# A decoder layer on eight cores: C spread by two DMAs through memory, gate weight loaded within the scans, keys' work earlier

**Profile.** One profiled execution on the slowest core, in us unless ns is written; L12 is line 12 of the kernel. 1 busy time (PEld: TensorE's weight loads), 2 busy tenths in 40 slices (PEclk: granted clock), 3 DMA queues, 4 the chain that ended last, 5 costly groups with the idle time before them and its releaser, 6 DMA issues.

```text
span 174.4 us, 3136 instructions; the slowest of 8 cores (172.7 to 174.4 us)
## 1 busy us (share of the span) xinstructions
PE 144.2 (83%) x837; PEld 111.4 (64%) x837; DVE 113.0 (65%) x214; ACT 91.1 (52%) x251; POOL 87.1 (50%) x95
## 2 busy tenths in 40 slices
PE   0199877995997499799999999995998797999850
PEld 0198776983885188557776887351678645888730
DVE  0008645869999989974999971459886452454452
ACT  1115546769997459965774600128667633144701
POOL 7914039932488799999799990222447000000000
PEclk9999999999699969999999999999699999999998
DMA  4799999999300200000000000399999900000001
GB/s 108 220 308 332 291 310 320 285 351 219 89 0 0 60 6 2 0 4 0 0 0 0 4 2 0 112 309 319 277 338 249 359 2 4 0 0 0 0 0 60
DMA packets 6752, 21.53 MB, mean 123 GB/s; under 512 B 3248, under 2 KB 3504, under 8 KB 5840
## 3 DMA queue, kind: packets, MB, share of 16 engines
q1 hardware_dynamic: 5152, 10.23, 20.5%
q0 software_dynamic: 864, 11.01, 20.0%
q10 hardware_dynamic: 720, 0.09, 0.4%
HBM read 21.07 MB, written 0.26 MB: 122 GB/s over the span
## 4 chain that ended last, share of the span: by engine, by line
PE 67%; DVE 13%; issue 6%; ACT 6%; DMA 4%; POOL 2%; DVEq 0%; SPq 0%; ACTq 0%; POOLq 0%
PE bank L1059 9%; PE bank L1276 8%; PE bank L1034 7%; PE bank L973 4%; PE bank L1068 4%; PE bank L1126 4%; PE bank L1230 4%; DMA win<-in_w_in 4%; DVE state L744 3%; PE bank L1014 3%; PE bank L1297 3%; PE bank L993 3%; PE bank L1216 3%; PE bank L1208 3%; PE bank L1258 2%
## 5 line engine op out<-in xcount | busy, mean ns | idle before, releaser
L368 POOL TENSOR_TENSOR prod<-state,c_all 128x512 f32<-128x512 f32 x31 | 40.4, 1318 | 11.3 <-DVE state L744 11.3
L497 ACT ACTIVATE decay<-dt,neg_a 128x126 f32<-128x126 f32 x128 | 39.0, 388 | 7.5 <-DVE state L744 6.9
L744 DVE TENSOR_TENSOR_SCAN state<-decay,bank 128x512 f32<-128x512 f32 x32 | 37.9, 1207 | 2.6 <-PE bank L1034 2.3
L1059 PEld LDWEIGHTS bank<-prod,ident 128*128 128x128 f32 x168 | 21.5, 200 | 1.8 <-issue 1.5
L1059 PE MATMUL bank<-prod,ident 128*128 128x128 f32 x168 | 22.5, 283 | 0.0
L1034 PE MATMUL bank<-diag_hi,du_t 128*128 128x512 f32 x32 | 16.9, 528 | 4.4 <-DVE state L744 3.0
L973 PE MATMUL bank<-xt,win 128*128 128x128 f32 x64 | 10.0, 326 | 7.9 <-DMA win<-in_w_in 7.9
L665 DVE SCALAR_TENSOR_TENSOR xs<-bank,cw,xs 128x126 f32<-128x126 f32 (+2 forms) x24 | 6.9, 341 | 14.0 <-ACT xs L440 13.4
L375 POOL TENSOR_TENSOR prod<-prod 128x512 f32<-128x512 f32 x11 | 14.3, 1296 | 1.6
L973 PEld LDWEIGHTS bank<-xt,win 128*128 128x128 f32 x64 | 9.6, 239 | 7.9 <-issue 7.9
L1034 PE MATMUL bank<-diag_lo,du_t 128*128 128x512 f32 x32 | 13.1, 409 | 0.0
(11 more groups left out here) (167 smaller groups left out, 294.9 us busy)
## 6 DMA issues: line engine op xcount, KB each, us to landing
win<-in_w_in SPq DMA_DIRECT2D x8, 512.0 KB, 11.6
gw<-in_gate_w POOLq DMA_DIRECT2D x2, 1792.0 KB, 17.9
uw<-in_up_w POOLq DMA_DIRECT2D x2, 1792.0 KB, 13.7
dw<-in_down_w POOLq DMA_DIRECT2D x2, 1792.0 KB, 21.2
wout<-in_w_out SPq DMA_DIRECT2D x1, 2048.0 KB, 16.6
gs_bc<-in_gate_s SPq DMA_DIRECT2D x1, 896.0 KB, 15.6
c<-in_ctx SPq DMA_DIRECT2D x4, 128.0 KB, 3.7
xt<-in_x_t SPq DMA_DIRECT2D x1, 256.0 KB, 3.1
```

Of the source, the lines that this page charges most:

```text
L368: pool.tensor_tensor(prod[:, q % PRING, :, b * L:(b + 1) * L], state[:, u % SRING, :, :], c_all[:, h * GH:(h + 1) * GH, b * L:(b + 1) * L] ...
L497: ins = act.activation(decay[:, q % DRING, :, n, 1:L], dt[:, d, :].rearrange("p (b l) -> p b l", b=BC)[:, :, 1:L], ACT.Exp, scale=neg_a[:, ...
L744: dve.tensor_tensor_scan(state[:, u % SRING, :, :].rearrange("p n l -> p (n l)"), decay[:, q % DRING, b, :, :].rearrange("p n l -> p (n l) ...
L1059: mm = pe.matmul(to, ident[:, :], prod[:, q % PRING, n, :], start=False, stop=(h == NH - 1 and n == left - 1))
```

**Timings so far.**

| what | value |
|---|---|
| median of 3 runs | 176.88 us |
| fastest of them | 176.85 us |
| profiled execution | 175.91 us |
| its span, slowest core | 174.4 us |
| PE busy | 144.2 us (83%) |
| DVE busy | 113.0 us (65%) |
| ACT busy | 91.1 us (52%) |
| POOL busy | 87.1 us (50%) |
| chain that ended last: PE, DVE, ACT, DMA | 67%, 13%, 6%, 4% |

**Reference program.**

```python
# x: (16, 64, 512); state-space layer with D_IN = 1024, N = 16, R = 32
x, gate = split(hidden @ W_in.T)
x = silu(conv(x))                          # 4 taps
ts, Bm, Cm = (rms_forward(v) for v in split(x @ W_x.T, [R, N, N]))
dt = softplus(ts @ W_dt.T + b_dt);  A = -exp(A_log)
def step(state, inp):                      # over the 64 tokens
    state = state * exp(dt_t[..., None] * A) + (dt_t * u_t)[..., None] * B_t[:, None, :]
    y = einsum('bdn,bn->bd', state, C_t)
    return (state, y)
y = (ys + x * D) * silu(gate)
x = layernorm(x_in + y @ W_out.T)
x = layernorm(x + linear_attention(x, ctx))   # 8 heads, keys and values from ctx
x = layernorm(x + ffn(x))                     # gate, up and down weights, FF = 1792
```

**Modification.** C is transposed once on TensorE (16 rows of 128 tokens), copied out by ScalarE and stored to a tensor in memory outside; ScalarE waits for the store ahead of its first copy of du_t and then issues a load that spreads the 8 KB to all 128 partitions (1 MB). The 32 matmuls and four copies are gone, and GpSimd's products wait for the load once. The gate weight of the last stage (3.5 MB) is loaded by GpSimd at step 8 of the scans, no longer after the last projection weight. `KEY_STEP` goes from 5 to 4 for the first sequence and from 19 to 16 for the second.

```diff
-READY_STEP, KEY_STEP = {0: 3, 1: 11}, {0: 5, 1: 19}
+READY_STEP, KEY_STEP = {0: 3, 1: 11}, {0: 4, 1: 16}
@@ constants
+        c_rows = nc.dram_tensor("c_rows", (NS, P), F32, kind="Internal").ap()
@@ GpSimd
-            need(pool, f"win{2 * PAIRS - 1}")
-            load_ffn("gw", gw, gate_w)
-                if u < NH * BC:
-                    pool.wait_ge(cbc_done, NG // NH * (h + 1))
+                if u == 0:
+                    need(pool, "c_all")
                 if s == 2 * NH * BC:
+                    load_ffn("gw", gw, gate_w)
                     pool.wait_ge(gate_full, 2)
                     pool.memset(wq_pad[:, :, :], 0.0).then_inc(pad_done, 1)
@@ ScalarE
             act.activation(tst[0:RK, :], prep_ps[0:RK, 0:P], ACT.Copy).then_inc(tst_done, 1)
+            act.wait_ge(c_t_full, 1)
+            act.activation(c_t[:, :], drive_ps[0][0:NS, 0:P], ACT.Copy).then_inc(c_t_done, 1)
+            act.wait_ge(c_t_done, 1)
+            act.dma_start(c_rows, c_t[:, :]).then_inc(c_row, 16)
             decays(0)
+            act.wait_ge(c_row, 16)
+            load("c_all", c_all[:, :, :], c_rows.partition_broadcast(P))
             du_by_token(0)
@@ VectorE
+            dve.tensor_scalar(c_nrm[:, :], held[:, RK + NS:64], rms[:, 2:3], None, ALU.mult).then_inc(c_done, 1)
             dve.tensor_scalar(b_nrm[:, :], held[:, RK:RK + NS], rms[:, 1:2], None, ALU.mult).then_inc(b_done, 1)
-            dve.tensor_scalar(c_nrm[:, :], held[:, RK + NS:64], rms[:, 2:3], None, ALU.mult).then_inc(c_done, 1)
             dt_times_x(0)
-            copy_c(0)
             du_low(0)
-            copy_c(1)
             scan(0)
             dt_times_x(1)
             scan(1)
-            copy_c(2)
-            copy_c(3)
             du_low(1)
@@ TensorE
+            pe.wait_ge(c_done, 1)
+            pe.transpose(drive_ps[0][0:NS, 0:P], c_nrm[:, :], ident[:, :]).then_inc(c_t_full, 1)
             pe.wait_ge(b_done, 1)
             project_dt(1)
-            c_for_all(0)
-            c_for_all(1)
             project_gate(3)
             du_by_token(0)
             for u in range(len(drive_ps) - 1):
                 drive(u)
             project_gate(4)
             project_gate(5)
-            c_for_all(2)
-            c_for_all(3)
             drive(len(drive_ps) - 1)
```

More of the change, by code:

```diff
@@ L97, in decoder @@
         drive_ps, sum_ps, att_ps, prep_ps = [bank[0], bank[1], bank[3]], [bank[2], bank[4]], bank[5:7], bank[7]
-        c_ps, out_ps, down_ps = sum_ps, prep_ps, bank[4]
+        out_ps, down_ps = prep_ps, bank[4]
         ident, ones = sb("ident", [P, P]), sb("ones", [P, P])
@@ L151, in decoder @@
         ssm_out, sq, rms = lb("ssm_out", [P, 64]), lb("sq", [P, 64]), lb("rms", [P, 3])
-        tsn, tst = lb("tsn", [P, RK]), lb("tst", [P, P])
+        tsn, tst, c_t = lb("tsn", [P, RK]), lb("tst", [P, P]), lb("c_t", [NS, P])
         b_nrm, c_nrm = lb("b_nrm", [P, NS]), lb("c_nrm", [P, NS])
@@ L176, in decoder @@
         names = (["xt", "cw", "cb", "bdt", "dsk", "a", "wx", "wdt", "wk", "wv", "wo", "wq", "bo", "gain", "us", "wout",
-                  "ds", "gs", "x_res", "gw", "uw", "dw"] + [f"win{p}" for p in range(2 * PAIRS)]
+                  "ds", "gs", "x_res", "gw", "uw", "dw", "c_all"] + [f"win{p}" for p in range(2 * PAIRS)]
                  + [f"ctx{j}" for j in range(BC)] + [f"ctx_t{j}" for j in range(BC)])
@@ L200, in decoder @@
             sem("gate_full"), sem("gate_exp"), sem("gate_step"), sem("gate_log"), sem("gate_sig"), sem("gate_done"))
-        cbc_full, cbc_done = sem("cbc_full"), sem("cbc_done")
+        c_t_full, c_t_done, c_row = sem("c_t_full"), sem("c_t_done"), sem("c_row")
         dt_full, dt_min, dt_exp, dt_log, dt_done, du_done, du_t_full, du_t_hi, du_t_done = (
@@ L720, in du_low @@
                                   held.bitcast(F32), ALU.subtract).then_inc(du_t_done, 1)
[L722 to L725, removed]
             def gate_bound(h):
@@ L1024, in drive @@
                     pe.wait_ge(conv_step, (TAPS - 1) * DC)
+                    pe.wait_ge(c_t_done, 1)
                 else:
@@ L1045, in sum_states @@
                     if d == 0:
-                        pe.wait_ge(cbc_done, NG)
+                        pe.wait_ge(b_lo_done, 1)
                         pe.wait_ge(diag_d_done, 1)
@@ L1079, in fill @@
                 return att_ps[n % 2]
[L1081 to L1093, removed]
             def value_out():
```

**Predicted.** TensorE was to bound the path up to the third scan, then VectorE, later TensorE. 1.95 + 0.4 (first C block) - 0.6, about 1.7 us, plus 0.5 for keys gave 2.2 us: 174.7 us, range 172.4 to 177.4 (8 in 10).

**After the run.** Change in run time: +2.4%.

The changed kernel took 181.5 us (median of 4 runs, 181.23 to 181.65) against 177.5 us of the kernel before in the same comparison (median of 4 runs, fastest 176.85). One of those four, at 191.31 us, fell in the chip's slower state; the ratio leaves it out. The ratio is 1.0242, with a 95% interval of 1.0206 to 1.0277: slower. The profiled execution has a span of 179.8 us on its slowest core.

What follows compares the result with a forecast made beforehand.

Steps and rivals of the forecast that it cites:

- the minus 0.6 us in the sum: At the first copy of du_t: ScalarE waiting for the store and issuing the load was to cost an estimated 0.6 us.
- The second block of C matmuls: On TensorE ahead of the third scan: removing these sixteen matmuls was to count in full, 1.95 us.
- The keys' term: In TensorE's full stretch of the scans: moving keys' work one step earlier, where TensorE idles, was to gain 0.5 us.
- The gate weight's load moved into the scans: On GpSimd inside the scans: issuing it costs about a microsecond, mostly hidden by the four state buffers.
- The later C: At about 34 to 36 us: C arrives later but meets a GpSimd with slack; no separate cost in the sum.
- The other side that I had named: Store of C shares DMA with weight loads: landing in 6.4 us, first drive some 3 us late, time about 178 us.

**Why the prediction was wrong.**

The forecast was 174.7 us with 172.4 to 177.4 as range; the kernel took 181.5 us, 1.0242 times the kernel before.

**The main cause is a wait of ScalarE.** It stands, ahead of the first copy of du_t, until an 8 KB store of C has landed. The store took 5.3 to 7.2 us, so the copy came 10.5 us after VectorE's copy of ssm_out, ahead of all that was changed, instead of 7.5, and the third scan 3.4 us late. With the load of C issued by SyncE, and so without that wait, but with both DMAs, the keys' new steps and the gate weight's place kept, the kernel took 177.23 us, a ratio of 1.0028 where the changed kernel had 1.0242.

**The step that failed first** is the minus 0.6 us in the sum, "ScalarE now waits for the store there and issues the load, an estimated 0.6 us". It measured 3.0 us, the delay of the copy of du_t. The estimate held only for a store of some 3 us. The 16 KB load that landed in 3.2 us had been the first on its queue at the start of the kernel; the store goes out beside the weight loads (197 GB/s in all from 27.4 to 32.8 us, while it is under way on core 1). The second row that I had read, a 4 KB load on the same queue that landed in 6.4 us, was the nearer one, and I gave it to the case against the forecast instead of to the sum. The Trainium skill (DMA: Bandwidth & Descriptors, Anatomy of one DMA) puts the fixed part of a transfer that GpSimd issues at about 2 us. The store here, issued by ScalarE, took 2.7 to 3.6 times that, while the output's store of 256 KB, issued by SyncE at the end of the kernel before with nothing beside it, landed in 2.0 us.

**What the sum left out is the clock.** TensorE was granted its full clock through this stretch before (1.00 from 20 to 40 us). Now it idled 1.29 and then 3.58 us, and its mean granted clock from 34 to 40 us was 0.60. The two chunks of the gate's projection between the first drives and the third took 2.6 to 3.6 us on the eight cores and not 1.95. With TensorE filled by unread matmuls in the gap they took 1.95 us again, and the way from the first scan to the third was 1.7 us shorter. The wait is not the only cause of the fall: with the load on SyncE, where ScalarE no longer waited for the store but the C matmuls were gone too, the clock still fell on five cores of eight. The Trainium skill (TensorE: Matmul & The Clock Gate, Part 1) says that the array's default state is throttled and that activity releases it; the clocks of these stretches agree.

**The second block of C matmuls was sized rightly.** This is the block ahead of the third drive, which the change takes away. With TensorE filled, and so at the full clock, the way from the first scan to the third fell from 8.03 us (17.52 - 9.49) to 6.26, that is by 1.8 us for the 1.95 that I had put. In the changed kernel the slower clock took the 1.7 us back. So the 3.4 us are made of 3.5 for the later first scan, minus 1.8, plus 1.7. Of the 3.5, ScalarE's wait made 3.0; the other 0.5 lies between the copy of du_t and the first scan (2.5 us instead of 2.0), where the drives' matmuls ran at the lower clock.

**The keys' term had the wrong sign for what was changed.** I put a gain of 0.5 us on "keys' work one step earlier" and passed over that the second sequence moved by three. The kernel before with the first sequence's keys alone one step earlier gave a ratio of 0.9838, and the stretch from the third scan to the layernorm fell by 1.8 us: the gain arises where the prediction put it, in the stretch in which TensorE had been full, and its size was too small by more than a factor of three. With the second sequence's at step 16 as well the ratio was 1.0075 and the stretch 2.9 us longer than with the first alone, 1.05 us longer than before: its first key matmul waits 1.61 us on TensorE until VectorE has read the first sequence's matrices from the same bank, and on five of eight cores the clock fell behind it, for 0.7 us or more on top.

**Two steps held.** The gate weight's load moved into the scans cost 0.3% alone (1.003, interval 1.0003 to 1.0057), close to nothing, as forecast. The later C, which was to meet a GpSimd with slack, does not hold the scans: with the load issued by SyncE, GpSimd waited 4.00 us for C on one core, and the third scan began there 2 us earlier than before, counted from ssm_out.

**The other side that I had named was the right one, and still too cheap.** A store of 6.4 us was to make the first drive 3 us late and the time 178 us. The first scan came 3.5 us late, 0.5 more than that; with it the clock's 1.7 us between the scans and the 1.1 us behind the third are most of what was missing to 181.5.

What stays open: why the store takes that long, and why some cores kept the clock through the same idle times with the load on SyncE while others lost it. On the store the packets in the trace say this much: on core 1, of the 5.3 us, the first packet began 2.7 us after the issue, the last ended 1.5 us after that, and its semaphore told of the landing 1.1 us later; on the other cores the first began 3.7 to 4.3 us after the issue. The weight loads on SyncE's queue were running in that time; the traffic was not taken away, so that it is the cause is not shown.

**What to carry to other kernels.**

Put a wait for a DMA on an engine with nothing else to do: here the wait sat ahead of ScalarE's first copy of du_t, which has no use for C, and moving it won back 2%. Price a small transfer by rows from the same traffic, not by those from an empty start, and ask of every block of matmuls that is removed what TensorE does in its place, as its clock can fall: here that cost 1.7 us, nearly the 1.8 that the block gave. When work of two sequences is moved in one plan, look up which buffers they share at the new steps, and measure each move alone: one of these was worth 1.6%, and the other undid it.

**What was not expected of the hardware.**

- Two idle times of TensorE of 1.29 and 1.48 us (to within 0.1 us), with 0.66 us of work between them, were followed by the lower clock on five of eight cores, and not on the three others, in one execution of the kernel with the load on SyncE. The two gate chunks that followed took 1.95 us on those three and up to 3.61 on another.
- An 8 KB store to memory outside took 5.3 to 7.2 us, as long as the load of 1 MB from there behind it (4.8 to 6.1 us).
- A product of a 128x128 float32 tile with the identity is recorded as two instructions; 56 such instructions took 6.52 us, 0.116 us each at the full clock.
